# A graph layer and a mixture of experts in one kernel: ranks as a running sum of half marks, with the steps of the loop, the opening, the filling and the end in another order

## Chip, core and metric

One core of a Trainium2 chip. The metric is the device time of one launch in microseconds (us); less is better.

## What is computed

`x` is (8, 1024, 128) in fp32, `adj` (8, 1024, 1024) in int32. The layer is

```python
# graph part, for each batch; N = 1024, S = 25
mask  = adj != 0
idx   = the first 25 columns of each row of mask, in order      # top_k of -arange
agg   = max over these neighbours of layernorm(x)[idx]
agg   = where(degree <= 25, maximum(agg, 0), agg)
x     = x + relu(concat([layernorm(x), agg]) @ W + b)
# expert part: 16 experts, 2 for each token
p     = top 2 of softmax(layernorm(x) @ gate_w + gate_b), divided by their sum
x     = x + sum over both of p_e * (silu(h @ w1[e]) * (h @ w2[e])) @ w3[e]      # h = layernorm(x)
```

## The kernel before

**Graph part.** The eight batches are cut into 16 chunks of 512 rows (k = 0 to 15; h = k % 2 is the half of the batch). A row's neighbour number r (its rank) is a running count over the row of `adj`. Neighbours 1 to 8 are looked up: VectorE finds their columns, GpSimd gathers their features from the table `feat` in device memory by 32 indirect DMAs a chunk (`gather`, L530), and VectorE takes their maximum (`near_reduce`). Neighbours 9 to 25 are taken by 17 "slots": a one-hot matrix of the transposed ranks (`make_onehot`, L840, on VectorE; the slots of `ACT_SLOTS` in two steps, `distances` L594 and `finish_onehot` L602, on ScalarE) is multiplied by the features on TensorE, 16 matmuls a slot (`slot_product`, L1237), and VectorE keeps the maximum (`take_max`, L850). Five PSUM banks and five one-hot buffers go round. Absent neighbours have features of zero.

**The ranks.** `make_member` (L749) turns a tile of `adj` into 0 or 1, `count_members` (L756) makes the running count, `rank_members` (L761) multiplies the two, so that a row holds its rank at members and 0 elsewhere, and `find_members` (L766) looks the ranks 1 to 8 up in it. SyncE's queue transposes the same tile into `rank_t` (`turn`, L373) by a DMA:

```python
member  = adj != 0
running = tensor_tensor_scan(member, member, add, max)
member  = member * running            # looked up by max_index, and transposed
```

**Order in the loop.** Each engine runs its own function `slots`, written out by hand, in which constants say at which of the 17 slots a step stands: while chunk k is multiplied, chunk k+1 is prepared (`prep`: member, count, find, layernorm of the next batch, written as `xs` and its two fp16 parts) and chunk k-1 is finished (`fin`: merge of the two maxima, the product with W, second layernorm, `pay` with the normalized rows, the transposes of x2 at L1267, logits, routing, and 16 indirect scatters of `pay` to the experts' regions of `dispatched`, L541). ScalarE's `root1` and `root2` (L607, L639) wait for statistics of VectorE. In a chunk of odd number ScalarE writes `xs` (`apply1`, L616, XS_AT = 11) and then `pay` (`apply2`, L646, PAY_AT = 12); TensorE transposes `pay` at slot 13. `lo_part` (L830, LO_AT = 14) completes the parts that TensorE reads in the next even chunk. `ln2_scale` (L883) waits until the scatters of the batch before have landed. The last near-maximum of a chunk stands at slot 15 (REDUCED).

**Opening.** SyncE's queue loads `adj`, `x` and the small weights, stores zeros over all 8 x 1025 rows of `feat` (L392, L394), waits for that, and then transposes the first chunk's four tiles, each followed by a load.

**Expert part.** 144 tiles of 128 pairs (a token and one of its experts), `UN` = 16 buffers. SyncE's queue loads a tile's rows (`load_rows`, L439), TensorE transposes them (L1320) and multiplies (L1336, L1345), GpSimd scatters the result by 144 indirect DMAs (L578). Rows that no token fills are written by 16 DMAs of 128 rows (`fill_up`, L445), which stand on SyncE's queue before the load of tile 26. The second half of the last batch is still routed during tiles 0 to 17. At the end the pairs are loaded in quads of four token tiles (L450), combined on VectorE (L1172, L1176) and stored from ScalarE's queue (L712).

Of the kernel before, what the change touches and what calls it, by code (L numbers as in the profile page):

```python
# [19 lines left out]
def build(nc, x, adj, W, bias, gate_w, gate_b, w1, w2, w3, out):  # L20
    f32, f16, i32, u32 = mybir.dt.float32, mybir.dt.float16, mybir.dt.int32, mybir.dt.uint32
    ALU = mybir.AluOpType
# [4 lines left out]
    P = 128  # L27
# [30 lines left out]
    assert len(ACT_SLOTS) * 2 < S and CT == 4  # L58
# [16 lines left out]
    FILL = NE * P  # L75
    BLOCKS = REGION // P
    assert TOKENS + P + FILL <= REGION and BLOCKS == 128
# [5 lines left out]
    feat = nc.dram_tensor("feat", (B * FEAT, C), f32).ap()  # L83
# [4 lines left out]
    with ctx:  # L88
# [10 lines left out]
        member = shared[:, 0, :].rearrange("p (t n) -> p t n", t=CT)  # L99
        running = shared[:, 1, :].rearrange("p (t n) -> p t n", t=CT)  # L100
        rank_t = (shared[:, 2, :], sb("rank_t", [P, NB * CH], f16)[:, :])
# [126 lines left out]
        s_ranked = sem("ranks_done")  # L228
# [64 lines left out]
        s_out = [sem(f"out_stored{i}") for i in range(GB)]  # L293

# [35 lines left out]
        FILL_AT = UN + 10  # L330
# [4 lines left out]
        NEAR_AT, MERGED_AT, PRODUCT_AT, X1_AT, STATS_AT, VAR_AT, RSTD_AT, APPLY_AT = 0, 0, 1, 2, 3, 4, 5, 6  # L335
        TURN_AT, LOGITP_AT, LOGITD_AT, PICK_AT, RANKP_AT, RANKD_AT, SEND_AT, MAP_AT = 8, 9, 10, (11, 12), 14, 15, 15, 17
        N_CONST = 17
        ROWS = 2
# [11 lines left out]
        def _(sp):  # L350
# [13 lines left out]
            def turn(k, h, i):  # L364

                sp.wait_ge(s_ranked, CT * k + i + 1)
# [6 lines left out]
                sp.dma_start_transpose(rank_t[h].rearrange("p (j c) -> p j c", j=NB)[:, :, i * P:(i + 1) * P], member[:, i, :])\  # L373
                    .then_inc(s_turned[i], 16)

            def store_features(b):
                sp.wait_ge(s_xs, b + 1)
                sp.dma_start(feat[ds(b * FEAT, N), :].rearrange("(t p) c -> p t c", p=P), xs[:, :, :])\
                    .then_inc(s_feat, 16)
# [5 lines left out]
            sp.dma_start(w_gnn[:, :, :], W.rearrange("(k p) o -> p k o", p=P)).then_inc(s_w, 16)  # L385
            sp.dma_start(bias_bc[:, :], bias.rearrange("(a o) -> a o", a=1).broadcast_to([P, C])).then_inc(s_w, 16)
            sp.dma_start(gw[:, :], gate_w).then_inc(s_w, 16)
            sp.dma_start(gb_bc[:, :], gate_b.rearrange("(a o) -> a o", a=1).broadcast_to([P, NE])).then_inc(s_w, 16)
            sp.wait_ge(s_const, N_CONST)

            for i in range(B * N // FILL):
                sp.dma_start(feat[i * FILL:(i + 1) * FILL, :].rearrange("(e p) c -> p e c", p=P),  # L392
                             fill[:, :, 0:C]).then_inc(s_absent, 16)
# [25 lines left out]
            sp.wait_ge(s_top, NCHUNK)  # L419
            for i in range(CT):  # L420
                sp.wait_ge(s_turned[i], 16 * NCHUNK)
# [19 lines left out]
            def fill_up():  # L441

                for e in range(NE):
                    row = sp.value_load(cnt_fill[0:1, e:e + 1], min_val=0, max_val=NE * REGION - P)
                    sp.dma_start(dispatched[ds(row, P), :], fill[:, e, :]).then_inc(s_filled, 16)  # L445
# [13 lines left out]
            load_rows(UN - 1)  # L459
            for j in range(UN, PAIR_TILES):  # L460
# [938 lines left out]
```

## Time and profile before

| | |
|---|---|
| runs | 1341.07, 1342.49, 1343.22 us; median 1342.49 |
| profiled execution | 1345.65 us, span 1343.9, granted TensorE clock 0.978 |
| busy in the span | TensorE 1243.0, VectorE 1090.5, ScalarE 964.9, GpSimd 979.3 us |

The profile names TensorE PE (PEld its weight loads), VectorE DVE, ScalarE ACT, GpSimd POOL; SPq and ACTq are the queues of SyncE and ScalarE that issue DMAs. "Idle before" is the time that the engine stood before a group, and the arrow names what ended it. A batch of the loop is about 133 us; the opening ends near 45, the loop near 1086, and the rest is the expert part.

### The profile page before, as it was taken

How to read it: one execution, taken by the hardware profiler on the slowest of the kernel's cores; microseconds unless marked ns; L12 is line 12 of the kernel's file. 1: busy time of each engine (PE TensorE's matmuls, PEld its weight loads, DVE VectorE, ACT ScalarE, POOL GpSimd, SP SyncE). 2: the span in 40 equal slices, each digit the busy share in tenths (PEclk: the TensorE clock that was granted, in tenths of full speed). 3: DMA queues.
4: the chain of work that ended last, by engine and by line, in shares of the span. 5: the costliest groups of instructions: out<-in, count | busy, mean ns of one | idle time of the engine just before them, and what ended most of it. 6: DMA issues, size and time to landing. Idle time of an engine off the chain costs nothing.

```text
span 1343.9 us, 24311 instructions
## 1 busy us (share of the span) xinstructions
PE 1243.0 (92%) x6928; PEld 712.1 (53%) x6928; DVE 1090.5 (81%) x2094; ACT 964.9 (72%) x1032; POOL 979.3 (73%) x806
## 2 busy tenths in 40 slices
PE   0899999989998999899989999998999996999994
PEld 0345454444444544454445444544455476999994
DVE  7879897979797979798979897989797855456875
ACT  1886979597859786978697869786878753455552
POOL 1678687888788868886888788778877856566665
PEclk9999999989998999899999999999999999999997
DMA  9634242434243424332433333334225332335664
GB/s 260 163 100 123 74 108 73 126 80 110 69 127 80 110 69 127 83 105 78 120 100 88 96 102 104 94 87 111 79 66 173 90 94 82 98 95 167 191 170 142
DMA packets 179007, 148.27 MB, mean 110 GB/s; under 512 B 85080, under 2 KB 157152, under 8 KB 178912
## 3 DMA queue, kind: packets, MB, share of 16 engines
q1 hardware_dynamic: 145376, 91.56, 25.4%
q0 software_dynamic: 25088, 51.50, 14.1%
q10 hardware_dynamic: 8448, 4.20, 1.1%
q8 instruction: 29, 0.48, 0.2%
q14 instruction: 66, 0.54, 0.1%
HBM read 97.80 MB, written 32.59 MB: 97 GB/s over the span
## 4 chain that ended last, share of the span: by engine, by line
PE 62%; DVE 14%; issue 11%; ACT 4%; POOL 3%; DMA 3%; SPq 2%; DVEq 1%; ACTq 0%; POOLq 0%
PE slot L1237 44%; PE slot L1336 9%; PE rk_ps L1345 4%; DVE onehot L840 4%; DVE agg L850 2%; POOL dispatched L541 2%; ACT xs L616 2%; POOL near L530 1%; PE slot L1320 1%; ACT pay L646 1%; SPq L392 1%; PE fin_ps L1273 1%; DMA xin<-in_x 1%; PE fin_ps L1267 1%; DVE stats L810 1%
## 5 line engine op out<-in xcount | busy, mean ns | idle before, releaser
L1237 PE MATMUL slot<-onehot,xparts 128*128 128x512 f16 x4352 | 967.3, 383 | 39.4 <-DVE onehot L840 38.4
L530 POOL DMA_INDIRECT near<-feat,nb_row x512 | 656.9, 1283 | 225.4 <-issue 152.4
L1237 PEld LDWEIGHTS slot<-onehot,xparts 128*128 128x128 f16 x4352 | 428.9, 99 | 545.1 <-issue 57.1
L602 ACT ACTIVATE onehot<-onehot,one 128x2048 f16<-128x2048 f16 x192 | 372.6, 1988 | 0.0
L850 DVE TENSOR_TENSOR agg<-slot,agg 128x512 f32<-128x512 f32 x256 | 174.9, 683 | 96.5 <-PE slot L1237 91.9
L594 ACT ACTIVATE onehot<-rank_t,slot_bias 128x2048 f16<-128x2048 f16 x96 | 186.7, 1992 | 79.8 <-PE slot L1237 79.7
L594 ACT ACTIVATE onehot<-shared,slot_bias 128x2048 f16<-128x2048 f16 x96 | 186.6, 1991 | 72.9 <-PE slot L1237 62.9
L541 POOL DMA_INDIRECT dispatched<-pay,pos_i x128 | 172.5, 1348 | 49.1 <-issue 37.8
L578 POOL DMA_INDIRECT pair_rows<-onehot x144 | 144.9, 1006 | 76.7 <-issue 60.3
L1336 PE MATMUL slot<-onehot,xs 128*128 128x128 f32 x1152 | 155.9, 279 | 7.6 <-DVE xs L1065 6.6
L756 DVE TENSOR_TENSOR_SCAN shared<-shared 128x1024 f16<-128x1024 f16 x64 | 146.7, 2292 | 2.2
L1336 PEld LDWEIGHTS slot<-onehot,xs 128*128 128x128 f32 x1152 | 140.9, 193 | 12.4 <-ACT onehot L698 8.1
L840 DVE TENSOR_SCALAR onehot<-rank_t 128x4096 f16<-128x4096 f16 x88 | 110.8, 1259 | 16.6 <-PE slot L1237 16.6
L703 ACT ACTIVATE onehot<-slot 128x256 f32<-128x256 f32 x144 | 55.2, 383 | 92.6 <-PE slot L1336 91.2
L840 DVE TENSOR_SCALAR onehot<-shared 128x4096 f16<-128x4096 f16 x88 | 108.3, 1232 | 7.7 <-DMA shared<-shared 7.7
L1159 DVE TENSOR_TENSOR onehot<-slot,onehot 128x256 f32<-128x256 f32 x144 | 60.8, 422 | 63.8 <-PE rk_ps L1345 58.3
L1345 PE MATMUL rk_ps<-adj_in,onehot 128*128 x576 | 88.8, 277 | 0.3 <-DVE onehot L1159 0.2
L766 DVE FIND_INDEX8 found<-wanted,shared 128x8 uint32<-128x1024 f16 x64 | 77.9, 1219 | 0.0
L1065 DVE COPY xs<-shared 128x512 f32 x144 | 62.4, 434 | 18.4 <-issue 4.3
L1345 PEld LDWEIGHTS rk_ps<-adj_in,onehot 128*128 128x128 f32 x576 | 76.2, 193 | 0.9 <-issue 0.6
L698 ACT ACTIVATE onehot<-slot 128x128 f32<-128x128 f32 x144 | 39.2, 273 | 19.3 <-PE slot L1320 19.3
L1320 PE MATMUL slot<-ident,onehot 128*128 128x128 f32 x144 | 39.4, 275 | 10.3 <-DMA onehot<-dispatched 10.3
(147 smaller groups left out, 791.9 us busy)
## 6 DMA issues: line engine op xcount, KB each, us to landing
adj_in<-in_adj SPq DMA_DIRECT2D x64, 512.0 KB, 4.7
onehot<-dispatched SPq DMA_DIRECT2D x144, 64.5 KB, 1.9
near<-feat,nb_row POOLq DMA_INDIRECT x512, 2.5
near<-pair_rows SPq DMA_DIRECT2D x16, 512.0 KB
xin<-in_x SPq DMA_DIRECT2D x8, 512.0 KB
feat<-fill SPq DMA_DIRECT2D x4, 1024.0 KB
feat<-xs SPq DMA_DIRECT2D x8, 512.0 KB, 6.4
shared<-in_L_ffn_w SPq DMA_DIRECT2D x2, 2048.0 KB
```

The source lines that it names most:

```text
L530: pool.indirect_dma_start(out=near[:, i, c, :], out_offset=None, in_=feat[:, :], in_offset=bass.IndirectOffsetOnAxis(ap=nb_row[:, h, i, c: ...
L541: pool.indirect_dma_start(out=dispatched[:, :], out_offset=bass.IndirectOffsetOnAxis(ap=pos_i[:, c, t:t + 1].bitcast(u32), axis=0), in_=pa ...
L578: pool.indirect_dma_start(out=pair_rows[:, :], out_offset=bass.IndirectOffsetOnAxis(ap=xd[:, row_slot(j), C:C + 1].bitcast(u32), axis=0), ...
L594: act.activation(onehot[:, ring(h, s), part], rank_t[h][:, part], ACT.Abs, bias=slot_bias[:, s:s + 1]).then_inc(s_dist, 1)
L602: last = act.activation(part, part, ACT.Relu, bias=one[:, 0:1], scale=-1.0)
L756: dve.tensor_tensor_scan(running[:, i, :], member[:, i, :], member[:, i, :], 0.0, ALU.add, ALU.max)\
L766: last = dve.max_index(found[:, i, :], wanted[:, :], member[:, i, :])
L840: dve.tensor_scalar(onehot[:, ring(h, s), :], rank_t[h], float(SG + s + 1), None, ALU.is_equal)\
L850: dve.tensor_tensor(agg[:, h, :], bank[ring(h, s)][:, :], agg[:, h, :], ALU.max).then_inc(s_max, 1)
L1237: last = pe.matmul(bank[r][:, :], xparts[:, h, j, part_, :], onehot[:, r, j * CH:(j + 1) * CH], start=(j == 0 and part_ == 0), stop=(j == ...
L1336: last = pe.matmul(bank[2 + j % 2][:, c * P:(c + 1) * P], w_tile[:, j % 2, c * P:(c + 1) * P], xd_t[:, j % 2, :], start=True, stop=True)
L1345: last = pe.matmul(y_ps[j % 2][:, 0:P], hid_t[:, j % 2, c * P:(c + 1) * P], w3_sb[:, ds(e, 1), c, :].rearrange("p a o -> p (a o)"), start= ...
```

## The change

- The ranks: `marks` holds 0.5 for a member, behind two columns of which the second is zero, in two tiles that take turns. The running sum adds each mark and the one before it, so that a member of rank r holds r - 0.5 and all else a whole number. That row itself is looked up (the values wanted are 0.5 less) and transposed; `rank_members` is gone. The comparisons of the slots are with r - 0.5, ScalarE's with twice the value.
- The order: both roots stand behind the one-hot steps of their slot; in odd chunks `pay` is at 11, `xs` at 12, its high part at 13 and `lo_part` at 15, VectorE's `ln1_scale` at 11. The steps of the last half batch in the expert part stand one to three tiles earlier.
- The opening: the small weights are loaded from ScalarE's queue; `feat` holds two batches in turn, so that 2050 rows of zeros are stored instead of 8200, from two queues; the features are stored between the second and the third transpose; the loads of the next tiles of `adj` follow all four. VectorE's statistics and scales of the first batch stand between the scans, its first three one-hots (slot 1's too, which was ScalarE's) ahead of the lookups. The first chunk's near-maxima stand at 8, 11, 13, 16.
- The filling: 16 DMAs of 640 rows each, ahead of the load of tile 16, from the counts that are known with the first half of the last batch; GpSimd waits for them before the second half's scatters.
- The end: the last copy of a tile's result stands ahead of the shares; the last eight token tiles are loaded, combined and stored one by one, over two queues.

```diff
-    REDUCED = (4, 9, 12, 15)
+    REDUCED, FIRST_REDUCED = (4, 9, 12, 15), (8, 11, 13, 16)
-    ROOT2_AT, SCALE2_AT, PAY_AT, X2_AT, LOGIT_AT, LOGITS_AT = 7, (8, 10), (9, 12), (10, 13), (12, 15), (12, 16)
-    LN1_AT, ROOT1_AT, SCALE1_AT, XS_AT, HI_AT, LO_AT = 8, 9, 10, 11, 12, 14
+    ROOT2_AT, SCALE2_AT, PAY_AT, X2_AT, LOGIT_AT, LOGITS_AT = 7, (8, 10), (9, 11), (10, 13), (12, 15), (12, 16)
+    LN1_AT, ROOT1_AT, SCALE1_AT, XS_AT, HI_AT, LO_AT = 8, 9, 11, 12, (12, 13), 15
...
+    TAIL_ROWS = CH + P
...
-    feat = nc.dram_tensor("feat", (B * FEAT, C), f32).ap()
+    feat = nc.dram_tensor("feat", (2 * FEAT, C), f32).ap()
...
-        TURN_AT, LOGITP_AT, LOGITD_AT, PICK_AT, RANKP_AT, RANKD_AT, SEND_AT, MAP_AT = 8, 9, 10, (11, 12), 14, 15, 15, 17
+        TURN_AT, LOGITP_AT, LOGITD_AT, PICK_AT, RANKP_AT, RANKD_AT, SEND_AT, MAP_AT = 6, 7, 8, (9, 10), 12, 12, 12, 14
...
@@ SyncE @@
             def turn(k, h, i):
-                sp.wait_ge(s_ranked, CT * k + i + 1)
+                sp.wait_ge(s_running, CT * k + i + 1)
...
-                sp.dma_start_transpose(rank_t[h]..., member[:, i, :])
+                sp.dma_start_transpose(rank_t[h]..., running[:, i, :])
             def store_features(b):
                 sp.wait_ge(s_xs, b + 1)
+                if not isinstance(b, int):
+                    sp.wait_ge(s_red, 2 * CT * (b - 1) + 1)
...
-            for i in range(B * N // FILL):
-                sp.dma_start(feat[i * FILL:(i + 1) * FILL, :]..., fill[:, :, 0:C]).then_inc(s_absent, 16)
-            sp.dma_start(feat[B * N:B * FEAT, :], fill[0:B, 0, 0:C]).then_inc(s_absent, 16)
-            sp.wait_ge(s_absent, 16 * (B * N // FILL + 1))
+            sp.dma_start(feat[0:FILL, :]..., fill[:, :, 0:C]).then_inc(s_absent, 16)
             for i in range(CT):
                 turn(0, 0, i)
+                if i == 1:
+                    sp.wait_ge(s_absent, 32)
+                    store_features(0)
+            for i in range(CT):
                 load_adj(1, i)
-            store_features(0)
...
                 for e in range(NE):
...
-                    sp.dma_start(dispatched[ds(row, P), :], fill[:, e, :]).then_inc(s_filled, 16)
+                    sp.dma_start(dispatched[ds(row, TAIL_ROWS), :].rearrange("(i p) c -> p i c", p=P),
+                                 fill[:, e:e + 1, :].broadcast_to([P, TAIL_ROWS // P, PW])).then_inc(s_filled, 16)
...
+            fill_up()
             for j in range(UN, PAIR_TILES):
-                if j == FILL_AT:
-                    fill_up()
...
@@ GpSimd @@
                 if j == SEND_AT:
+                    pool.wait_ge(s_filled, NE * 16)
                     scatter(B - 1, range(CT, NB), B + 1, NCHUNK)
...
@@ ScalarE @@
-                    if fin and s == ROOT2_AT:
-                        root2(k - 1)
...
                     for step, ahead in ((finish_onehot, s + AHEAD), (distances, s + AHEAD + 1)):
...
+                    if fin and s == ROOT2_AT:
+                        root2(k - 1)
+                    if prep and h and s == ROOT1_AT:
+                        root1(b + 1)
...
@@ VectorE @@
             def make_member(k, i):
...
-                dve.tensor_scalar(member[:, i, :], adj_in[:, i, :], 0.0, None, ALU.not_equal).then_inc(s_member, 1)
+                dve.tensor_scalar(marks[:, i % 2, 2:N + 2], adj_in[:, i, :], 0.0, 0.5, ALU.not_equal, ALU.mult).then_inc(s_member, 1)
             def count_members(k, i):
...
-                dve.tensor_tensor_scan(running[:, i, :], member[:, i, :], member[:, i, :], 0.0, ALU.add, ALU.max)
+                dve.tensor_tensor_scan(running[:, i, :], marks[:, i % 2, 1:N + 1], marks[:, i % 2, 2:N + 2], 0.0, ALU.add, ALU.add)
...
-            def rank_members(k, i):
-                dve.wait_ge(s_running, CT * k + i + 1)
-                dve.tensor_tensor(member[:, i, :], member[:, i, :], running[:, i, :], ALU.mult).then_inc(s_ranked, 1)
...
-                last = dve.max_index(found[:, i, :], wanted[:, :], member[:, i, :])
+                last = dve.max_index(found[:, i, :], wanted[:, :], running[:, i, :])
...
             for i in range(CT):
                 make_member(0, i)
                 count_members(0, i)
-                rank_members(0, i)
-            ln1_stats(0, 0)
-            ln1_scale(0)
+                if i == 0:
+                    ln1_stats(0, 0)
+                if i == 1:
+                    ln1_scale(0)
+            lo_part(0)
+            for s in range(AHEAD):
+                if s == ACT_SLOTS[0]:
+                    first_act_onehot()
+                make_onehot(0, 0, s)
...
```

## Rows read from the trace of the kernel before

**Rows 1.** Busy time of each engine in one middle batch (us, and instructions).
```profile
core 0: us, PE busy (x) PEld busy (x) DVE busy (x) ACT busy (x) POOL busy (x), PEclk, DMA share, GB/s
542.50:675.30 132.80, 128.96 (x632) 62.85 (x632) 114.01 (x202) 104.72 (x75) 104.35 (x81) 0.97 0.37 97
```

**Rows 2.** List of waits: us in total, times, the longest.
```profile
PE fin_ps L1267 <- ACT pay L646: 25.1, 8, 3.9
```

**Rows 3.** Timeline of TensorE around waits: start, us, engine, line, shapes, [idle before].
```profile
279.96 9.32 PE L1237 MATMUL slot<-onehot,xparts 128*128 128x512 f16 x32
...
566.68 7.07 PE L1237 MATMUL slot<-onehot,xparts 128*128 128x512 f16 x32
...
677.59 1.12 PE L1267 MATMUL fin_ps<-ident,pay 128*128 128x128 f32 x4 [3.89 <-ACT pay L646]
...
941.49 9.64 PE L1237 MATMUL slot<-onehot,xparts 128*128 128x512 f16 x32
```

**Rows 4.** Timelines of ScalarE and VectorE ahead of the wait at 677.59.
```profile
664.59 0.21 ACT L607 ACTIVATE std<-std 128x8 f32<-128x8 f32 x1 [2.96 <-DVE std L818]
...
672.40 3.17 ACT L616 ACTIVATE xs<-xin,std 128x128 f32<-128x128 f32 x8
675.48 2.06 ACT L646 ACTIVATE pay<-x,std 128x256 f32 x4
...
668.59 0.16 DVE L885 SCALAR_TENSOR_TENSOR std<-mv,std 128x4 f32<-128x4 f32 x1
```

**Rows 5.** Groups of GpSimd in 542.5 to 675.4: busy us, mean ns, idle before.
```profile
L530 POOL DMA_INDIRECT near<-feat,nb_row x65 | 83.2, 1281 | 23.9 <-issue 19.5 <-DVE nb_row L784 4.4
L541 POOL DMA_INDIRECT dispatched<-pay,pos_i x16 | 22.1, 1381 | 4.9 <-issue 4.9
```

**Rows 6.** Groups of VectorE over the whole span.
```profile
L756 DVE TENSOR_TENSOR_SCAN shared<-shared 128x1024 f16<-128x1024 f16 x64 | 146.7, 2292 | 2.2
...
L840 DVE TENSOR_SCALAR onehot<-rank_t 128x4096 f16<-128x4096 f16 x88 | 110.8, 1259 | 16.6 <-PE slot L1237 16.6
...
L761 DVE TENSOR_TENSOR shared<-shared 128x1024 f16<-128x1024 f16 x64 | 43.5, 680 | 0.1
```

**Rows 7.** Timelines of VectorE and GpSimd: a product and two gathers.
```profile
658.21 0.68 DVE L761 TENSOR_TENSOR shared<-shared 128x1024 f16<-128x1024 f16 x1
...
658.36 1.37 POOL L541 DMA_INDIRECT dispatched<-pay,pos_i  x1 [0.30 <-issue]
...
663.19 0.94 POOL L530 DMA_INDIRECT near<-feat,nb_row  x1 [0.30 <-issue]
```

**Rows 8.** Timeline of the opening, all engines.
```profile
5.70 12.68 SPq L392 DMA_DIRECT2D feat<-fill  x4
...
19.55 1.64 DVE L810 BATCH_NORM_STATS2 stats<-xin 128x6 f32<-128x128 f32 x8
...
31.16 2.60 SPq L373 DMA_TRANSPOSE shared<-shared  x1
...
38.45 5.43 PE L1237 MATMUL slot<-onehot,xparts 128*128 128x512 f16 x16 [38.45 <-DVE onehot L840]
...
44.79 30.39 PE L1237 MATMUL slot<-onehot,xparts 128*128 128x512 f16 x140 [0.91 <-ACT onehot L602]
```

**Rows 9.** Timeline of VectorE in the last chunk.
```profile
1057.64 0.17 DVE L883 TENSOR_SCALAR pay<-pay 128x8 int32<-128x8 int32 x1 [2.13 <-POOLq L558]
```

**Rows 10.** Timelines around the filling, and a row of the DMA issues (median us to landing).
```profile
1087.63 0.99 POOL L541 DMA_INDIRECT dispatched<-pay,pos_i  x1 [9.12 <-DVEq L962]
...
1124.57 17.42 SPq L445 DMA_DIRECT2D dispatched<-fill  x16
...
1144.82 0.48 PE L1320 MATMUL slot<-ident,onehot 128*128 128x128 f32 x1 [10.28 <-DMA onehot<-dispatched]
...
dispatched<-fill SPq DMA_DIRECT2D x1, 1032.0 KB, 11.2
```

**Rows 11.** Timeline of the end.
```profile
1326.89 0.26 ACT L708 ACTIVATE onehot<-rk_ps 128x128 f32<-128x128 f32 x1
...
1336.79 1.14 DVE L1172 SCALAR_TENSOR_TENSOR onehot<-near,weight,x 128x128 f32<-128x128 f32 x4 [6.96 <-DMA near<-pair_rows]
```

More of the change, by code:

```diff
@@ L98, in build @@
         shared = sb("shared", [P, 4, NB * CH], f16)
-        member = shared[:, 0, :].rearrange("p (t n) -> p t n", t=CT)
-        running = shared[:, 1, :].rearrange("p (t n) -> p t n", t=CT)
-        rank_t = (shared[:, 2, :], sb("rank_t", [P, NB * CH], f16)[:, :])
+        running = shared[:, 0, :].rearrange("p (t n) -> p t n", t=CT)
+        rank_t = (shared[:, 1, :], sb("rank_t", [P, NB * CH], f16)[:, :])
+        marks = shared[:, 2:4, :].rearrange("p r f -> p (r f)")[:, 0:2 * (N + 2)].rearrange("p (r n) -> p r n", r=2)
         wanted = sb("wanted", [P, SG], f16)
@@ L293, in build @@
         s_out = [sem(f"out_stored{i}") for i in range(GB)]
+        s_tail = [sem(f"last_pairs_loaded{i}") for i in range(NB)]
+        s_tail_out = sem("last_out_stored")
         def wait(eng, s, value):
@@ L475, in _ @@
                         load_pairs(q)
-            for b in range(B - 2, B):
-                for u in range(UN):
-                    sp.wait_ge(s_yst[u], 16 * (b + 2))
-                for q in range(2 * b, 2 * b + 2):
-                    load_pairs(q)
+            for u in range(UN):
+                sp.wait_ge(s_yst[u], 16 * B)
+            for q in range(2 * B - 4, 2 * B - 2):
+                load_pairs(q)
+            load_last(sp, range(0, NB, 2))
+            for i in range(1, NB, 2):
+                store_last(sp, i)
         @block.gpsimd
@@ L1146, in _ @@
             neighbour_rows(0, 0)
-            lo_part(0)
-            for s in range(AHEAD):
-                make_onehot(0, 0, s)
-            dve.wait_ge(s_const, N_CONST)
             dve.tensor_copy(taken[:, 0, :], region[:, :]).then_inc(s_cc, 1)
@@ L1215, in _ @@
                         combine(q, 1)
-            for q in range(QUADS - 4, QUADS):
-                if q == QUADS - 2:
-                    shares(TILES - NB, TILES, 1)
-                    dve.wait_ge(s_share, 6)
+            for q in range(QUADS - 4, QUADS - 2):
                 combine(q, 0)
                 combine(q, 1)
+            shares(TILES - NB, TILES, 1)
+            dve.wait_ge(s_share, 6)
+            for g in range(2):
+                dve.wait_ge(s_out[2 * (B - 1) % GB + g], 16 * (2 * (B - 1) // GB))
+            for i in range(NB):
+                g, t = 2 * (B - 1) % GB + i // QT, LAST + i
+                dve.wait_ge(s_tail[i], 16)
+                dve.scalar_tensor_tensor(out=res[:, g, i % QT, :], in0=pairs_in[:, g, i % QT, 0:C], scalar=weight[:, 0, t:t + 1],
+                                         in1=x1[:, t, :], op0=ALU.mult, op1=ALU.add).then_inc(s_c1, 1)
+                dve.wait_ge(s_c1, t + 1)
+                dve.scalar_tensor_tensor(out=res[:, g, i % QT, :], in0=pairs_in[:, g, i % QT, C:2 * C], scalar=weight[:, 1, t:t + 1],
+                                         in1=res[:, g, i % QT, :], op0=ALU.mult, op1=ALU.add).then_inc(s_res, 1)
         @block.tensor
```

111 lines of the change are left out of this document (66 added, 45 removed).

## The prediction

> **What bounds the kernel now.** I read four views, in this order: the busy time of each engine by stretch, the list of waits, the timelines of the engines around TensorE's longest gap, and the groups of instructions by line. In a middle batch of 132.8 us TensorE is busy 128.96, VectorE 114.01, ScalarE 104.72, GpSimd 104.35 [rows 1]: TensorE is the bound, the others have some room. Inside the loop the waits name one large hole of it: 25.1 us over 8 waits for `pay`, before the transposes of x2 [rows 2]. The timeline shows one of them: TensorE stands 3.89 us, and the transposes take 1.12. The 32 matmuls after such a wait take 9.3 to 9.6 us against 7.07 of an undisturbed pair of slots, for they begin at the lower clock of 1.2 GHz [rows 3]. ScalarE shows why: it waits 2.96 us in a square root for VectorE's statistics, and then writes `xs` (3.17) before `pay` (2.06), though the scale for `pay` is there at 668.7 [rows 4].
>
> GpSimd is nearer to the bound than its busy share says. In that batch its 65 gathers and 16 scatters are busy 83.2 + 22.1 us, and each has 0.30 us of issue before it (19.5 + 4.9); only 4.4 us is a wait, for `nb_row` [rows 5]. Taking off that wait, a batch costs GpSimd about 132.8 - 4.4 = 128.4 us.
>
> **The change, part by part.** The sum is made against the profiled execution (1345.65 us with a span of 1343.9), which is 3.2 us over the median of 1342.49; I move the median by the same sum.
>
> *Ranks.* Per batch eight products of members and counts go: 8 x 0.680 = 5.4 us of VectorE [rows 6]. They were not on TensorE's path, which VectorE's spare 18.8 us covers [rows 1]. The running sum stays an instruction of 128x1024 f16 with two inputs. The trace has none whose first input starts one element earlier; between nothing (or less) and the doubling of its 2.29 us I take the same 2.29, its own row [rows 6], because it already takes over two element times at VectorE's pace and so gains nothing from packed access. Marks with a second scalar operation: between the same time and a doubling of about 0.7, I take the same; a doubling would add 5.6 us a batch to VectorE, no more than was removed. The transposes and lookups read another tile of the same shape: nothing.
>
> *Order of ScalarE.* The roots move behind the one-hot steps and `pay` goes ahead of `xs`. Without the root's wait in front of the one-hot of slot 13, ScalarE is done with that some 3 to 4 us before 672.4, about when the scale is there, and `pay` ends near 670.8 instead of 677.5. TensorE asks for it at 677.59 - 3.89 = 673.7: 3 us of room [rows 3, 4]. So the wait goes, with its tail: six large ones of 3.9 and one of 0.8 give 24.1 (the 25.1 less the last chunk's 0.9, which stays); the slow transposes 6 x 0.5 = 3.0; the lower clock up to 2.5 each (first and last of six shown [rows 3]; two between are milder), 12.2 together. **-39.3 us.** A batch of TensorE alone is then 132.9 - 3.9 - 2.4 - 0.5, about 126.2. What is late next: the one-hot of slot 16 and the next chunk's slot 1 on ScalarE, each with about 1 us of room, since two activations of 3.9 us and `xs` follow `pay`. That is why I do not count a further gain.
>
> *GpSimd becomes the next limit.* 128.4 us of its work does not fit in 126.2. The removed products give it something back: a gather that starts inside a product takes 1.37 us, 0.43 over the 0.94 of an undisturbed one, and ends 0.84 us after the product does [rows 7]. Not all eight hit a gather so; the gain lies between 0 and 8 x 0.43 = 3.4 us, and I take 1.6. Against it stands that the 4.4 us in which GpSimd idled also swallowed collisions: of 28 us a batch (105.3 busy less 81 x 0.95) some 28 x 4.4/133 = 0.9 come back. So 128.4 - 1.6 + 0.9 = 127.7, 1.5 us over TensorE's 126.2, in six batches: **+9.0 us.** The place: `lo_part` moves from slot 14 to 15, where it now stands on VectorE behind the near-maximum that waits for the last gather, and TensorE's next chunk waits for `lo_part`. Room there is only about 1.6 us.
> This is where the Trainium skill speaks against the change. Its page SBUF — State Buffer, section on which operations take the shared port pair, says that a two-input elementwise operation takes only the read interface, and that writing descriptors needs the other. By it the removed products give GpSimd nothing, 129.3 a batch, and this term is +18.6. The rows above do not agree with it [rows 7], so it stays a rival.
>
> *Last chunk.* VectorE waited 2.13 us there for GpSimd's scatters of the batch before [rows 9]. GpSimd now comes up to 3 us later against TensorE, and the gap of 0.9 becomes 4 to 5 us, part of it the clock: **+4.0.**
>
> *Opening.* Before, the queue of the transposes is blocked by the four megabytes of absent rows (12.68 us from 5.70), and the fourth transpose is issued at 31.16; TensorE starts at 38.45, and its second slot at 44.79, after 0.91 us more for ScalarE's one-hot [rows 8]. Now 1 MB is stored, weights are loaded from ScalarE's queue, and VectorE's statistics (from 19.55, some 2.9 us with aggregation and scale) stand between the scans while four products (2.7) are gone, so the fourth scan ends near 19.8. The transpose then takes between 2.6 (its issue alone) and 6.0 (31.16 to the one-hot before 38.45) [rows 8]; I take 4.2 as nothing else is on the queue. One-hot 1.25 [rows 6]: TensorE at 25.3, 13.1 earlier, and the 0.91 gone: **-14.0.** The lookups of neighbours now follow the first three one-hots (3 x 1.25), so GpSimd starts about 10 us earlier against TensorE's 14; I estimate that the first chunk's last gather lands some 4 us too late for slot 16 and that `xs` of the next chunk is late by half of it: **+2.0.**
> The feature table is now two batches in turn; the added wait asks for a reduction of the chunk before, long done: nothing.
>
> *Filling.* The 16 fills held the row loads for 17.42 us, TensorE stood 10.28 us at tile 26, and resumed at 1144.82 at the lower clock (0.48 for a transpose), some 1.2 us more [rows 10]. They move ahead of row load 16, to when the first half's positions are known (1087.6 [rows 10]), and write five times as much, 5.3 MB. Bounds: by the one large fill, 1 MB in 11.2 us [rows 10], 57 us; by the absent rows, 4 MB issued in 12.68 us [rows 8], 16 us. Nearest is the latter, the same kind of rows back to back; with its landing I take 24. Then the load of tile 16 lands near 1113. It is wanted near 1114, ten tiles of two us before tile 26 (1134.5): **-11.5.** GpSimd's new wait for the fills stands before the second half's scatters, which need positions that come later: nothing. GNN steps two or three tiles earlier: same work, nothing.
>
> *End.* The last rows: the last copy, now ahead of the shares' table load, need not wait for it (1326.89, up to 1.4 earlier), but two scatters are still ahead of its own; loads by single tiles begin VectorE's chain 1.5 us before 1336.7 [rows 11], and eight dependent pairs cost it 1.5 more than now; smaller stores 0.5. Between +1 and -3: **-1.0.**
>
> Sum: -39.3 + 9.0 + 4.0 - 14.0 + 2.0 - 11.5 - 1.0 = **-50.8**, so 1294.9 for the profiled execution and **1291.7** for the median.
>
> **Rivals.** (A) the above, 1291, its own range 1282 to 1300: 0.51.
> (B) GpSimd keeps up: collisions fall by 3 us, `lo_part` is never late. The +9.0 and most of +4.0 and +2.0 fall away: 1277. For it: an undisturbed gather is 0.94, so 0.3 us of luck in phase on few gathers is enough. 0.20.
> (C) The removed products give GpSimd nothing: 129.3 a batch, 3.1 x 6 = 18.6 in place of 9.0, and waits of 3 us a batch can bring some of the lower clock back: 1303. For it: the row is one gather of many. Against it: that row. The page named above would have it so. 0.12.
> (D) The gap does not close: `pay` is still late because VectorE's scale is late; the change does not do what its order says. Only opening, filling and end count, -26: 1316. 0.08.
> (F) The larger fills hold the row loads: 57 us in the queue would stall tile 16 until about 1145. -11.5 becomes 0 to +18: 1303 to 1321. 0.05.
> (E) Slower: the odd start, one element off, slows the running sum. Place: VectorE, 8 a batch. Its 114.0 - 5.4 = 108.6 us have 24 us up to the old 132.9; with 4 more scans in the opening and the gains of opening, filling and end to eat up, it decides from about 3.2 us more per scan (5.5 instead of 2.29). Then the batch is 108.6 + 8 x 3.2 = 134.2 and the time 1343 and up. Against it: no row with 1024 elements is that slow. 0.03.
> 0.01 stays for D and F together, near the old time.
>
> **Numbers.** Predicted 1291. Range 1274 to 1306: A, B, C whole, the lower part of F. Faster 0.96, within 0.2% (2.7 us, about what a measurement can tell) 0.01, slower 0.03.
>
> **What would show it.** Right: no wait of TensorE for `pay` in the chunks of odd number; GpSimd without its wait for `nb_row` in middle batches; VectorE waiting for gathers at slot 15; a batch of 127 to 128 us; TensorE's first product near 25; no 10 us hole at tile 26. Wrong: a batch of 126.2 (B), over 129 (C), the wait of 3.9 still there (D), a hole at tile 16 (F), the running sum over 2.4 us (E).

## The result, and the profile after

The changed kernel takes **1312.4 us** (median of 4 runs, 1311.5 to 1314.5), beside 1342.9 (4 runs, 1341.1 to 1346.7) of the kernel before on the same chip: ratio 0.977, 95% interval 0.975 to 0.980. The prediction was 1291 with a range to 1306: the sign is right, and 20 of the 51 us are missing. The profiled execution has 1311.8 with a span of 1310.0, 33.9 less than before, against the 50.8 of the sum. (The kernels of the experiments stand beside runs of the kernel before on their own chip: 1342.3, 1346.1 and 1342.7 us for the three groups. Across groups compare the ratios.)

I cut both spans at two points: TensorE's second slot, where the first chunk is under way (44.79 before), and its first transpose of an expert tile (1085.7 before, the first start of L1320). After the change the first slot begins at 25.94, and the seventeenth matmul, the first of the second slot, starts at 32.3 (timeline of TensorE up to 32.3 us; before in [rows 8]):

```profile
25.94 6.54 PE L1282 MATMUL slot<-onehot,xparts 128*128 128x512 f16 x16 [25.94 <-DVE onehot L871]
```

| stage | before | after | difference | the sum had |
|---|---|---|---|---|
| opening, to the second slot | 44.8 | 32.3 | -12.5 | -14.0 |
| loop, to the first expert tile | 1040.9 | 1019.5 | -21.4 | -24.3 |
| experts and end | 258.2 | 258.1 | 0.0 | -12.5 |

So one step failed outright, the filling, and the loop came out 2.9 short, the opening 1.5. First the list of waits of the changed kernel, TensorE's and then GpSimd's (us in total, times, longest):

```profile
PE slot L1282 <- DVE onehot L871: 25.9, 1, 25.9
PE slot L1282 <- DVE xparts L855: 11.8, 6, 4.0
PE slot L1365 <- DMA onehot<-dispatched: 11.0, 1, 11.0
...
PE fin_ps L1312 <- ACT pay L666: 3.1, 2, 2.4
...
POOL near L549 <- DVE nb_row L808: 37.1, 9, 29.0
...
POOL dispatched L560 <- DMA dispatched<-fill: 11.7, 1, 11.7
```

The 25.1 us for `pay` [rows 2] are gone. In their place TensorE waits for the low part of the features (`xparts`), once in each of six batches, and GpSimd, which waited 3.1 to 4.4 us a batch for `nb_row` ([rows 5] is one of them), has only the opening's 29.0 and 8 us in all the rest: it works nearly without a stop. The timeline shows how the two hang together:

```profile
656.33 7.07 PE L1282 MATMUL slot<-onehot,xparts 128*128 128x512 f16 x32
...
661.30 0.69 DVE L816 TENSOR_TENSOR halves<-near 128x512 f32<-128x512 f32 x1 [4.89 <-DMA near<-feat,nb_row]
...
662.75 1.22 DVE L855 TENSOR_TENSOR xparts<-xs,xparts 128x1024 f16<-128x1024 f32 x1
...
664.19 3.62 PE L1282 MATMUL slot<-onehot,xparts 128*128 128x512 f16 x16 [0.80 <-DVE xparts L855]
```

VectorE stands 4.89 us until the last gather is there, reduces, and only then computes the low part for which TensorE waits. In other batches the wait is longer and costs clock as well; the 16 matmuls behind 4.01 us take 6.49, not 3.62, for they run at the lower level of 1.2 GHz:

```profile
534.65 6.49 PE L1282 MATMUL slot<-onehot,xparts 128*128 128x512 f16 x16 [4.01 <-DVE xparts L855]
```

The filling, on SyncE's queue, TensorE and GpSimd (timeline; before in [rows 10]):

```profile
1057.54 30.14 SPq L463 DMA_DIRECT2D dispatched<-fill  x16
1088.49 20.59 SPq L457 DMA_DIRECT2D onehot<-dispatched  x13
...
1095.14 0.47 PE L1365 MATMUL slot<-ident,onehot 128*128 128x128 f32 x1 [11.01 <-DMA onehot<-dispatched]
...
1095.66 0.97 POOL L560 DMA_INDIRECT dispatched<-pay,pos_i  x1 [11.69 <-DMA dispatched<-fill]
```

The fills occupy the queue for 30.14 us, and the first row load behind them is issued at 1088.49. TensorE has no rows for tile 16 and stands 11.01 us, as long as the 10.28 that it stood at tile 26 before. GpSimd's wait ends at 1095.66, so the fills took 1095.66 - 1057.54, some 38 us, and not 24. The hole has only changed its place.

### The profile page after: what moved, and what is told of

It is laid out like the page before. It is cut to its first block, busy times and chain, and to the rows that moved or that the text cites. A ratio compares the mean times of both kernels' runs of the same rounds, so it can differ in the third digit from the quotient of the medians.

```text
span 1310.0 us, 24403 instructions
## 1 busy us (share of the span) xinstructions
PE 1235.3 (94%) x6928; PEld 710.7 (54%) x6928; DVE 1052.0 (80%) x2033; ACT 955.0 (73%) x1028; POOL 987.1 (75%) x806
## 4 chain that ended last, share of the span: by engine, by line
PE 55%; POOL 22%; issue 10%; DVE 5%; SPq 3%; DMA 3%; POOLq 0%; DVEq 0%; ACT 0%; ACTq 0%
PE slot L1282 38%; POOL near L549 12%; POOL dispatched L560 10%; PE slot L1381 9%; PE rk_ps L1390 4%; SPq L463 1%; DMA near<-feat,nb_row 1%; PE slot L1365 1%; DVE onehot L871 1%; SPq L462 1%; DMA xin<-in_x 1%; SPq L454 1%; DVE xparts L855 1%; PE fin_ps L1305 1%; PE fin_ps L1304 1%
## 5 line engine op out<-in xcount | busy, mean ns | idle before, releaser
L1282 PE MATMUL slot<-onehot,xparts 128*128 128x512 f16 x4352 | 963.0, 381 | 37.7 <-DVE onehot L871 25.9
L622 ACT ACTIVATE onehot<-onehot,one 128x2048 f16<-128x2048 f16 x190 | 368.7, 1988 | 0.0
L614 ACT ACTIVATE onehot<-shared,slot_bias 128x2048 f16<-128x2048 f16 x94 | 182.7, 1991 | 62.1 <-PE slot L1282 54.7
L560 POOL DMA_INDIRECT dispatched<-pay,pos_i x128 | 177.4, 1386 | 61.0 <-issue 38.1
L598 POOL DMA_INDIRECT pair_rows<-onehot x144 | 153.7, 1067 | 59.5 <-issue 47.3
L1381 PEld LDWEIGHTS slot<-onehot,xs 128*128 128x128 f32 x1152 | 141.5, 193 | 10.3 <-ACT onehot L720 5.2
L871 DVE TENSOR_SCALAR onehot<-shared 128x4096 f16<-128x4096 f16 x88 | 111.0, 1262 | 2.4 <-DMA shared<-shared 2.4
L816 DVE TENSOR_TENSOR halves<-near 128x512 f32<-128x512 f32 x64 | 43.8, 685 | 49.4 <-DMA near<-feat,nb_row 49.4
```

What stands on the lines that cost most here:

```text
L560: pool.indirect_dma_start(out=dispatched[:, :], out_offset=bass.IndirectOffsetOnAxis(ap=pos_i[:, c, t:t + 1].bitcast(u32), axis=0), in_=pa ...
L598: pool.indirect_dma_start(out=pair_rows[:, :], out_offset=bass.IndirectOffsetOnAxis(ap=xd[:, row_slot(j), C:C + 1].bitcast(u32), axis=0), ...
L614: act.activation(onehot[:, ring(h, s), part], rank_t[h][:, part], ACT.Abs, bias=slot_bias[:, s:s + 1], scale=2.0).then_inc(s_dist, 1)
L622: last = act.activation(part, part, ACT.Relu, bias=one[:, 0:1], scale=-1.0)
L871: dve.tensor_scalar(onehot[:, ring(h, s), :], rank_t[h], SG + s + 0.5, None, ALU.is_equal)\
L1282: last = pe.matmul(bank[r][:, :], xparts[:, h, j, part_, :], onehot[:, r, j * CH:(j + 1) * CH], start=(j == 0 and part_ == 0), stop=(j == ...
```

## The experiments

First the four that undo one part each.

**e1: the filling as before.** 128 rows at tile 26, GpSimd's wait dropped.

```diff
-    sp.dma_start(dispatched[ds(row, TAIL_ROWS), :] ..., fill[:, e:e+1, :].broadcast_to([P, TAIL_ROWS // P, PW]))
+    sp.dma_start(dispatched[ds(row, P), :], fill[:, e, :])
...
-            fill_up()                       # ahead of row load 16
+                if j == UN + 10: fill_up()  # ahead of row load 26
```

> The changed kernel with the filling as it was before the change: 128 rows per expert, started at tile 26 of the pair loop, with the counts copied late, and without the wait of GpSimd for it. Theory 1 (the 640-row fills cost what they were meant to save): the first row loads no longer queue behind 5.3 MB, so the 11.0 us hole of TensorE at tile 16 is gone, and a hole of 5 to 12 us comes back at tile 26; the time from the last position product to the end stays about 258 us, the total 1308 to 1316. Theory 2 (the hole at tile 16 has another cause, for example the dispatch scatter itself): the hole at tile 16 stays near 11 us and a second one comes at tile 26; total above 1318.

1307.3 us (1304.1 to 1307.7), ratio 0.9737 (0.9721 to 0.9753), 5 us less than the changed kernel. The expert part is 253.0 and not 258; the hole is back at tile 26 with 5.2 us. Theory 1: the new filling did not only fail to gain, it cost 5 us. It also shows that some of the old hole goes without a new filling: with the old one, and the last half batch's steps earlier, the hole is 5.2 us and not 10.3. Why it is shorter no run separates.

**e2: fills of 384 rows.** One constant. It holds for this input, whose counts I worked out; other inputs can need up to 640.

```diff
-    TAIL_ROWS = CH + P
+    TAIL_ROWS = 3 * P
```

> The changed kernel with 384 rows per fill instead of 640 (enough for the counts of this input, where an expert's second half grows by at most 215 rows). Theory 1 (the hole at tile 16 is the time to move the bytes of the fills): issue of 16 fills falls from 30.1 to about 18 us, they land about 23 us after 1057.5 instead of 37.7 us, the hole of 11.0 us at tile 16 and GpSimd's 11.7 us wait are gone; total 1301 to 1304. Theory 2 (a fixed cost of each fill, or the scatter queue in front of them): issue and hole stay within 3 us of what they are; total 1309 to 1313.

1298.3 us (1296.2 to 1300.2), ratio 0.9674 (0.9656 to 0.9692): 14 less than the changed kernel. The queue is held for 19 us, and row loads follow at once:

```profile
1054.41 19.13 SPq L463 DMA_DIRECT2D dispatched<-fill  x16
1074.35 36.36 SPq L457 DMA_DIRECT2D onehot<-dispatched  x23
```

There is no wait of TensorE for rows in its list at all, and the expert part takes 245.5: -12.7, what the prediction had for filling and end together (-12.5). So the step's mechanism was right, and its one number, how long the fills last, was wrong. (The other 3 us of 15.5 between the profiled executions are a start of the expert part at 1048.9 instead of 1051.8; phases of GpSimd move this by as much between kernels, below.)

**e3: the old order.** Roots ahead of the one-hot steps, `pay`, `xs`, scale, high and low part at their old slots.

```diff
-    PAY_AT = (9, 11); SCALE1_AT, XS_AT, HI_AT, LO_AT = 11, 12, (12, 13), 15
+    PAY_AT = (9, 12); SCALE1_AT, XS_AT, HI_AT, LO_AT = 10, 11, (12, 12), 14
```

> The changed kernel with the old order on ScalarE and TensorE alone: the roots ahead of pay and xs in their old slots, pay and xs, scale, hi and lo parts where they stood. Theory 1 (the order is what the loop gained by): TensorE's six waits of 3.9 us for pay are back, a batch takes 132.9 us instead of about 129, GpSimd waits for its list of rows in every batch again, and the loop is 18 to 24 us longer; total 1330 to 1336. Theory 2 (the loop gained by the removed products and the half marks on VectorE): total stays below 1320.

1313.4 us (1312.9 to 1314.3), ratio 0.9783 (0.9766 to 0.98). **Theory 1, my prediction's, falls**: without the new order the kernel is as fast as with it. The waits for `pay` are back, but in the six middle batches they are 1.7 to 2.1 us, half their old length, and what follows them runs at the full clock (0.66 for the transposes, 1.12 in [rows 3]):

```profile
650.20 0.66 PE L1311 MATMUL fin_ps<-ident,pay 128*128 128x128 f32 x4 [1.73 <-ACT pay L666]
```

**e4: the product back.** A pure extra, to a tile that nothing reads.

```diff
+                dve.tensor_tensor(spare[:, :], running[:, i, :], running[:, i, :], ALU.mult)
                 last = dve.max_index(found[:, i, :], wanted[:, :], running[:, i, :])
```

> The changed kernel with one 128 x 1024 fp16 product per tile put back on VectorE between scan and index search, as a pure extra (its result goes to a spare tile). Theory 1 (each product keeps GpSimd from writing its descriptors for about 1.4 us when they meet, as the one row at 658.36 had it): GpSimd's batch grows by 1 to 2 us, the waits of TensorE for the low parts grow by as much in each of 7 batches; total +6 to +12. Theory 2 (such a product leaves GpSimd alone, and VectorE has slack): total within 2 us of the changed kernel's 1312.

1312.4 us (1312.3 to 1314.5), ratio 0.9779 (0.9761 to 0.9797). Theory 2: alone, the product costs nothing.

Neither of the two parts that could have made the loop faster is needed for it. That left two theories: they cover for each other, or something else in the change is the cause. The next group tells.

**e5: both back.** The edits of e3 and e4 together.

> The changed kernel with both taken back that made no difference alone: the old order of roots, pay and xs, and the extra 128 x 1024 product per tile on VectorE. Theory 1 (the old gap was a loop through VectorE's list of rows, GpSimd, the reduction and pay, and either change alone breaks it): with both back GpSimd waits 3 to 4.4 us for nb_row in every batch again, TensorE 3.5 to 3.9 us for pay, a batch takes 131 to 133 us; total 1328 to 1336. Theory 2 (the loop gained by neither, but by the half marks or the look-up in the running sum): a batch stays at 128 to 129 us, total within 3 us of 1313.

1345.4 us (1337.6 to 1350.7 in 10 runs), ratio 0.9985 (0.9961 to 1.001). That is theory 1 by its waits and its batch, but the whole gain is gone, more than I expected. Even the earlier opening brings nothing: TensorE's first product is at 26.1, but GpSimd's first gather only 5.4 us earlier than before (37.2 for 42.6) and its second batch 138.2 us long, where it was 130.5. The waits have their old length and tail:

```profile
669.94 1.11 PE L1315 MATMUL fin_ps<-ident,pay 128*128 128x128 f32 x4 [3.65 <-ACT pay L668]
```

and GpSimd waits for its lists again. From e3 to e5, where only the product differs, a middle batch grows from 127.7 to 132.2 us (GpSimd's starts are the bounds; columns as in [rows 1]). The two ran on different chips, but on e5's own chip e6 and e8 have batches of 129.1 and 129.3 beside the changed kernel's 129.0, so that the chip is not the cause:

```profile
532.10:659.80 127.70, 125.97 (x634) 62.00 (x633) 109.40 (x193) 104.61 (x75) 102.73 (x81) 1.00 0.37 101
```

```profile
548.00:680.20 132.20, 128.27 (x626) 61.96 (x626) 114.02 (x201) 104.21 (x74) 105.16 (x80) 0.97 0.37 98
```

VectorE has 4.6 us more to do (114.02 against 109.40), and the batch is longer by 4.5, though VectorE is idle for 18 us in either. In the old order its products stand ahead of the list of rows and of the scale for `pay`, and there they are on the path.

**e6: the low part first.** The wait that TensorE has now, taken away.

```diff
+                    if prep and h and s == LO_AT: lo_part(b + 1)
                     reduced = FIRST_REDUCED ...
...
-                    if prep and h and s == LO_AT: lo_part(b + 1)
```

> The changed kernel with the low part of the features computed ahead of the neighbour reduction on VectorE, so that TensorE's six waits for xparts (11.8 us) have no cause of their own. Theory 1 (GpSimd's 64 gathers and 16 scatters, 1.27 and 1.44 us each with 0.3 us between, set the batch at 128 to 129 us): the six waits go, and as much time shows at another place or as lag of TensorE; batch as before, total 1309 to 1314. Theory 2 (the local order on VectorE sets the batch): all 11.8 us are gained, total 1299 to 1302.

1318.5 us (1316.9 to 1319.8), ratio 0.98 (0.9774 to 0.9825). The six waits for `xparts` are gone, and five of 10.5 us for `logits` (VectorE, behind the same gathers) have come; to the first expert tile it is 1026.4 us from TensorE's first product, 1025.9 in the changed kernel. Theory 1: it is not the local order. The total is a little higher than expected because the hole at tile 16 is 15.0 us on this chip (11.0 on the first); so it is in e5 and e7 too, which ran beside it.

**e7: seven gathers.** The kernel leaves out the eighth neighbour of each row.

```diff
-                for c in range(SG):
+                for c in range(SG - 1):
                     pool.indirect_dma_start(out=near[:, i, c, :], ...)
```

> The changed kernel with 7 gathers per tile in place of 8 (the eighth neighbour of each row is left out of the maximum). It removes 8 of the 80 indirect transfers of a batch from GpSimd, 8 x 1.57 = 12.6 us. Theory 1 (GpSimd sets the batch): GpSimd's batch would be 116, so TensorE's own work takes over at about 126 us; the waits for xparts are gone, GpSimd waits about 10 us per batch; 7 batches gain 2.5 to 3 us each and the last chunk some 2 to 4; total 1288 to 1296. Theory 2 (TensorE or VectorE sets it): total within 3 us of 1312.

1294.8 us (1293.5 to 1298.1), ratio 0.9627 (0.9599 to 0.9655). With 8 of GpSimd's 80 transfers gone TensorE never waits in the loop: it is busy for the whole batch (first column after the length), which is now 125.6 us.

```profile
519.40:645.10 125.70, 125.70 (x635) 62.05 (x633) 109.21 (x193) 104.28 (x75) 94.04 (x73) 1.00 0.37 98
645.10:770.60 125.50, 125.50 (x633) 61.86 (x632) 109.21 (x193) 104.24 (x75) 93.87 (x73) 1.00 0.38 99
```

So TensorE's own batch is 125.6 (the prediction had 126.2), and GpSimd sets the 129 of the changed kernel.

**e8: small fills, later.** 128 rows at tile 28, with the counts copied right behind the second routing; good for any input.

```diff
+            dve.tensor_copy(cnt_fill[:, :], taken[:, B + 1, :])       # behind route_second
...
+                if j == UN + SEND_AT: fill_up()
```

> The changed kernel with 128-row fills after the last row tiles' scatter place, at tile 28 of the pair loop, and the counts copied right behind the second routing. It moves a fifth of the bytes and GpSimd waits for none of them. Theory 1 (bytes ahead of the first row loads are what the changed filling costs): no hole at tile 16; the counts are there before tile 28, so that the 5.2 us hole that 128-row fills at tile 26 left shrinks to 1 to 4 us; total 1298 to 1304, at most 3 us above the kernel with 384-row fills (1298.3). Theory 2 (a late start of any fill costs about 5 us by the transfers of the pairs in flight): total 1305 to 1308.

1302.6 us (1301.5 to 1304.1), ratio 0.9677 (0.9651 to 0.9703), the ratio of e2. The hole is 2.5 us, at the load behind the fills. Theory 1, and a version that beats both kernels without relying on the data.

**e9 and e10: what makes the fills slow.** To e8 I add 16 writes of 640 rows each, at the place of the changed kernel's fills, to a buffer that nothing reads; rows of 512 bytes in e9, of 516 in e10. (The expectations speak of eight writes and half the bytes. That was a slip: there are 16, 5.2 MB in e9 and 5.3 in e10, as many bytes as the changed kernel's fills. Theory 1 scales to 24 to 26 us for e9 and to 36 to 40 for e10.)

```diff
+    scratch = nc.dram_tensor("scratch", (NE * 5 * P, W), f32)      # W = C in e9, C + 1 in e10
...
+                sp.dma_start(scratch[e*5*P:(e+1)*5*P, :] ..., fill[:, e:e+1, 0:W].broadcast_to([P, 5, W]))
```

> The kernel with 128-row fills at tile 28, and with it, where the changed kernel issues its fills, eight extra writes of 640 rows x 512 bytes each into a buffer that nothing reads. Theory 1 (the odd row of 516 bytes is what makes the fills slow): these 2.6 MB go like the absent rows of the opening, 4 MB in about 18.7 us, so 12 to 13 us, and TensorE's hole at tile 16 stays under 3 us. Theory 2 (the bytes alone, or the scatters running beside them): the same as the 516-byte twin within 2 us.

> The twin with rows of 516 bytes. Theory 1 (odd rows cost): half the bytes of the changed kernel's fills take half its 37.7 us, 18 to 20 us, against 12 to 13 us for the 512-byte twin. Theory 2: equal within 2 us.

One run each: 1310.7 and 1316.7 us. The timeline of the queue, and then two windows (last columns: granted clock, busy share of the DMA engines, GB/s), and the row of the DMA issues (median us from issue to landing), first of e9:

```profile
1057.01 20.01 SPq L482 DMA_DIRECT2D scratch<-fill  x16
```

```profile
1060.00:1070.00 10.00, 7.81 (x62) 6.91 (x61) 5.37 (x20) 6.86 (x16) 7.24 (x8) 1.00 0.97 275
1070.00:1080.00 10.00, 8.10 (x63) 6.99 (x62) 4.12 (x11) 4.87 (x18) 4.48 (x5) 1.00 0.97 282
```

```profile
scratch<-fill SPq DMA_DIRECT2D x16, 320.0 KB, 5.0
```

and the same views of e10:

```profile
1056.47 27.07 SPq L482 DMA_DIRECT2D scratch<-fill  x16
```

```profile
1060.00:1070.00 10.00, 7.94 (x62) 6.92 (x61) 4.94 (x20) 7.52 (x18) 7.30 (x8) 1.00 1.21 185
1070.00:1080.00 10.00, 8.79 (x77) 8.35 (x75) 6.06 (x19) 5.53 (x21) 5.80 (x6) 1.00 1.20 203
```

```profile
scratch<-fill SPq DMA_DIRECT2D x16, 322.5 KB, 10.4
```

Four bytes more in a row, and the same DMA engines, full in both, move 185 to 203 GB/s in place of 275 to 282. In the same windows the changed kernel has 189 and 197. From the first issue to the last landing the sixteen writes take 23.6 us in e9 (1057.0 to 1080.6) and 36.7 in e10 (1056.5 to 1093.2), both as theory 1 has them. With 512 bytes TensorE has no hole at tile 16 at all (one of 6.3 us comes later, behind the real fills), with 516 one of 9.8 us there and one of 3.8 later. Theory 1, for the row. Rows of 516 bytes back to back also start at addresses that are no multiple of 512; whether the length of the row or its start is the cause was not separated. The Trainium skill's page DMA: Bandwidth & Descriptors, section Specifications, gives 512 B as the least size of a transfer at line rate. A row of 516 bytes is above that and still goes at two thirds of the pace, so that size alone does not tell it.

**e11: e8 with the old order.** The edits of e3 and e8 together.

> The kernel with 128-row fills at tile 28 and the old order of roots, pay and xs: what is left of the change is the earlier opening and the lighter count of members. Theory 1 (GpSimd sets the batch, and either change alone frees it): the same as with the new order, ratio to the kernel before 0.966 to 0.970. Theory 2 (the new order adds to it once the filling is out of the way): ratio 0.972 or more.

1305.9 us (1305.3 to 1307.4), ratio 0.9726 (0.971 to 0.9741). By the number that I had set, theory 2; but e8 ran on another chip, whose kernel before was slower (1346.1) and more scattered, and in us the two are 3.3 apart. By their traces 1.8 of it are in the loop (1027.9 against 1026.1) and the expert parts are the same (250.3 and 250.1). Whether the new order is worth 2 or 3 us once the filling is out of the way stays open; it is not worth 39.

**e12: a short scan in place of e4's product.** 304 columns, 0.78 us.

```diff
+                dve.tensor_tensor_scan(spare[:, :], running[:, i, 0:304], running[:, i, 0:304], 0.0, ALU.add, ALU.add)
```

> The changed kernel with a second scan per tile over 304 columns, about 0.68 us, as long as the 128 x 1024 product that was put back without any effect, at the same place and with the same wait. Theory 1 (a scan, not a product, keeps GpSimd from its gathers; gathers beside the long scan took 1.83 us against 0.94 us alone): GpSimd's batch grows by 2 to 5 us, the loop by 14 to 35 us; total 1326 to 1347. Theory 2 (gathers are long beside scans for another reason, or are made up for between them): total within 3 us of 1312.

1307.8 us (1307.0 to 1308.4), ratio 0.9736 (0.9718 to 0.9753), against 0.9772 of the changed kernel: **faster** by some 4 us, with more work in it. Both theories are wrong. A batch takes 127.5, and GpSimd waits 1.3 us in most of them for `nb_row`. (The expert part is 259.8 us, 1.7 more than in the changed kernel; the gain is all in the loop.)

## Why the prediction was right and wrong

The batch in all these kernels, as GpSimd's length from batch 3 to batch 8 (starts of every 64th gather, every 56th in e7, over five), with its waits for `nb_row` and the mean of one of its transfers between 150 and 1040 us:

| kernel | batch, us | wait for nb_row, us | mean transfer, ns |
|---|---|---|---|
| before | 132.3 | 26.8 | 1301 |
| after | 129.0 | 7.8 | 1297 |
| e3, old order | 128.0 | 14.1 | 1290 |
| e4, product back | 128.8 | 4.8 | 1301 |
| e5, both back | 132.5 | 32.6 | 1310 |
| e6, low part first | 129.1 | 4.7 | 1302 |
| e7, seven gathers | 125.7 | 71.8 | 1302 |
| e12, short scan | 127.5 | 11.1 | 1277 |

The waits are a sum over the whole stretch; in e3 and e5 one of 10 us is in it, in e7 one of 11.5, which stands in the second batch, before the five that are measured. Where the loop's code is the same, the batch still differs: e1, e2, e8, e9 and e10 have the changed kernel's loop and 128.7 to 129.3 us, e11 has e3's loop and 129.0. So the 1.0 between e3 and the changed kernel is no gain of the old order.

- **Bound of the kernel before.** Read rightly as far as it went: TensorE had 125.6 us of its own (126.2 forecast) and lost the rest to the wait for `pay` and the clock behind it.
- **Ranks: "not on TensorE's path, which VectorE's spare 18.8 us covers". Wrong.** This is the step of the loop that failed. Idle time over a batch is no cover for a chain in it: the products stood ahead of the list of rows and of the scale, and with the old order taking them out is worth 4.5 us a batch (e5 against e3; 3.5 against e11), as much as there was to gain. The runs show that the products cost this much there; that they do it through these two waits is read from the traces' order, and GpSimd's waits for `nb_row` of 2.9 to 4.2 us a batch in e5, 0.9 in e3, agree with it.
- **Order of ScalarE: -39.3.** (One of its six slow transposes, behind the wait that ends at 809.06, took 0.66 us and not 1.12, so that 0.5 too much is booked.) The gap closed, as the step says, and e4 shows that the order alone suffices for it. But so does the lighter VectorE alone, down to a wait of 1.7 us without loss of clock. The part has no price of its own: it gives 3.7 us a batch when it is alone (e4 against e5) and nothing beside the other. The sum of the loop stayed about right by luck: the whole gap was booked once, under one of two causes.
- **GpSimd becomes the next limit: right** in kind and place: the wait is for `lo_part`, behind the reduction at slot 15, and e7 shows that GpSimd sets the pace. In size it was 127.7, and measured 129.0: in six batches 7.8 us more. Some of this came back, as the last chunk's wait for `pay` became 2.4 us and not 4 to 5. The loop ended 2.9 short; I have not shown each part of the difference.
- **The 1.6 us that the removed products give GpSimd.** The 1.37 us of [rows 7] are of a scatter to `dispatched`, not of a gather; the shortest scatter takes 0.97, so the surplus was 0.41, near the 0.43 of the prediction. It was one of few. Of the transfers that start within a product, 39 in the kernel before have a mean of 1.10 us and e4's 32 one of 1.04, against 0.94 undisturbed: 0.10 to 0.16 each, so 0.4 to 0.9 us a batch, and other instructions take their place. Rival C (129.3 a batch, products give nothing) has the better number. The Trainium skill's page SBUF — State Buffer, section Who interferes with whom, lists `tensor_scalar` and copies as what can keep GpSimd from writing descriptors, and infers that a two-input product does not. The changed kernel's trace agrees for the one-hots: 103 transfers that start within one have a mean of 1.67 us (this and the counts below between 150 and 1040 us). On the product it does not: transfers started within one end 0.81 to 0.93 us after it, as those in a one-hot do; the product is just short. A scan, which that section does not list, holds them longest (52, mean 2.29).
- **Opening: right but for the 0.91.** -12.5 for -14.0, first product at 25.9 for 25.3. TensorE's wait of 0.91 us before its second slot is gone, yet that slot comes 6.4 us after the first, as before (6.3): the first 14 matmuls of the first slot now start 0.43 us apart, the pace of the lower clock, where 9 did. What the wait gave back, the clock took. GpSimd's first gather moved by 7.9 us (42.6 to 34.7) where I had 10.
- **Filling: -11.5 became +1.4, the largest miss.** The choice between 16 and 57 us fell on the row "nearest", the absent rows, "the same kind of rows back to back". They are not the same kind: they have 512 bytes, the fills 516. As many bytes in rows of 512 take 23.6 us at this place (e9), the prediction's 24; in rows of 516 they take 36.7 (e10), and the fills took 38. So the row accounts for nearly all of the miss. Rival F came true in its mild form. The hole that goes at tile 26 comes back at tile 16 (11.0 for 10.3), and GpSimd waits 11.7 us as well, so that the gain is nothing. With 12.9 off for this step, 2.9 for the loop and 1.5 for the opening, and 0.4 more for the end, the sum is the 33.9 that was measured.
- **End: right**, last product to the end 16.5 us, before 18.0: -1.4 for -1.0.

What stays open: why e12 is faster than the changed kernel. Its GpSimd has the shortest transfers (1277 ns; 20 ns less on 80 of them is 1.6 us a batch, and the batch is 1.5 shorter), though more scans could hold them. As many as in the changed kernel start inside a long scan or a one-hot (156 and 155), but they are held for less: 2.24 and 1.61 us in the mean against 2.29 and 1.67. The extra instruction shifts VectorE against GpSimd, so that they start nearer to its end; that fits the means, but I did not vary the shift by itself.

## What to carry to other kernels

When one change takes out work and reorders it, undo each part alone and both together: here each alone cost nothing and both together some 29 us (ratio 0.9985 against 0.9772), and neither "the order did it" nor "the products did it" would have been true. An engine's idle time is cover only for work that stands in that idle time, so follow the chain from the instruction that is removed to the wait it feeds. Before a transfer is sized by another one, compare the bytes of a row and not only the total; and ask how long a large write ahead of small loads holds their queue: fills that held it for 27 us or more cost TensorE a hole of 10 to 15 us, and ones that held it for 19 to 20 us cost none at that place.

## What the runs showed of the hardware

- Rows of 516 bytes were written at 185 to 203 GB/s, rows of 512 at 275 to 282, from the same tile, at the same place (e9, e10, one run each); the sixteen writes took 36.7 and 23.6 us to the last landing. Before the change the absent rows, also 512 bytes, went at 322 between 6 and 24 us with little else running.
- An indirect transfer of GpSimd that starts while VectorE runs a scan, a one-hot comparison or a two-input product in fp16 ends 0.75 to 0.93 us after that instruction, whatever was left of it (three of the changed kernel's 103 within a one-hot are an exception: they start in its first 0.02 us and end 0.12 after it); one that starts within an index search is not held (52 in the changed kernel, mean 0.95). In e12's timeline the three cases are next to each other (0.94 is undisturbed, 1.55 started within the one-hot, 2.56 within the scan; 0.98, within the short scan's last 0.2 us, is hardly longer):

```profile
660.46 0.94 POOL L551 DMA_INDIRECT near<-feat,nb_row  x1 [0.30 <-issue]
...
662.50 1.35 DVE L875 TENSOR_SCALAR onehot<-shared 128x4096 f16<-128x4096 f16 x1
663.10 1.55 POOL L551 DMA_INDIRECT near<-feat,nb_row  x1 [0.31 <-issue]
...
666.34 2.29 DVE L786 TENSOR_TENSOR_SCAN shared<-shared 128x1024 f16<-128x1024 f16 x1
666.82 2.56 POOL L551 DMA_INDIRECT near<-feat,nb_row  x1 [0.30 <-issue]
...
669.13 0.78 DVE L792 TENSOR_TENSOR_SCAN spare<-shared 128x304 f16<-128x304 f16 x1
669.69 0.98 POOL L551 DMA_INDIRECT near<-feat,nb_row  x1 [0.30 <-issue]
```

- Waits of TensorE of 1.7 to 2.1 us in e3 were followed by matmuls at 2.4 GHz (0.66 us for four transposes), waits of 3.6 to 4.0 by ones at 1.2 GHz, mostly at once (1.1 in e5, 6.49 for 3.62 in the changed kernel), in three cases only behind the transposes (waits of 3.89 before the change, 3.64 in e3, 3.65 in e5, each with transposes of 0.66). In between it went either way: 16 matmuls behind a wait of 3.10 us took 3.62 in e10, behind one of 3.15 they took 6.52 in e8.
- The running sum whose first input begins one element earlier takes what the old one took:

```profile
L784 DVE TENSOR_TENSOR_SCAN shared<-shared 128x1024 f16<-128x1024 f16 x64 | 146.7, 2292 | 3.6 <-DVE shared L775 1.6
```
